# The end of the first attention layer and the last layer's statistics and projection, merged into one stage

## The edit

The new function `attend_and_project` does in one block what `attend` "a2" and `project` "p3" did in two. The projection's tiles run two groups behind the attention's: in round t the attention handles group t while the tiles of group t-2 are projected, three before and four after the normalisation (ACT) and the next group's sums (PE). The last round has two tiles' worth of drain. The sums have one set of four PSUM banks in place of two, so that PE can start the sums of group t+1 only when ACT has normalised group t. The addition of the residual moves from PE (one matmul of three) to DVE (`m + h`). The copy of the transposed tile out of PSUM moves from DVE to ACT. "g3" and its end, and all stages ahead of "a2", are unchanged.

```diff
--- before.py
+++ after.py
+def attend_and_project(nc, k, tag, bias, gamma, beta, ptag, load_weights, outputs, att):
...
+        psY = es.enter_context(nc.psum_tensor(tag + "psY", [P, NK, 2, D], F32))
+        pj = Projection(nc, k, ptag, s, es, outputs, None, att=att, self_score=True)
+        block = es.enter_context(nc.Block())
...
+        def tiles_of(t):
+
+            return range((t - 2) * G, (t - 1) * G if t < NG + 1 else NT + 2) if t >= 2 else range(0)
...
+        @block.tensor
+        def _(pe):
+            def biased(t):
+                pe.wait_ge(S["t"], t + 1)
+                reach(pe, S["n"], t)
+                for n in range(NK):
+                    two = slice(2 * n, min(2 * n + 2, G))
+                    w = two.stop - two.start
+                    to = psY[:, n, 0:w, :].rearrange("p g d -> p (g d)")
+                    nc.tensor.matmul(to, k.ident[:, :], wide(m[:, t % 2, two, :]), start=True, stop=False)
+                    nc.tensor.matmul(to, k.ones[0:1, :], wide(bias_row[0:1, 0:w, :]), start=False, stop=True
+                                     ).then_inc(S["y"], 1)
+
+            def project_tile(n):
+                if n < NT:
+                    pj.turn(pe, n)
+                if 1 <= n <= NT:
+                    pj.multiply(pe, n - 1)
+
+            pe.wait_ge(S["row"], 64)
+            biased(0)
+            for t in range(NG + 2):
+                at = tiles_of(t)
+                if t == 2:
+                    pe.wait_ge(pj.S["w"], 16 * 4)
+                    pe.wait_ge(pj.S["fold"], 6)
+                for n in at[:3]:
+                    project_tile(n)
+                if t + 1 < NG:
+                    biased(t + 1)
+                for n in at[3:]:
+                    project_tile(n)
+
+        @block.scalar
+        def _(a):
+            def residual(t):
+                reach(a, S["t"], t - 1)
+                for g in range(G):
+                    n = t * G + g
+                    ins = nc.scalar.activation(h[:, t % 2, g, :], k.x[:, n, :], ACT.Relu, bias=k.shift[:, n:n + 1],
+                                               scale=k.rstd[:, n:n + 1])
+                ins.then_inc(S["h"], 1)
+
+            def project_tile(n):
+                if n < NT:
+                    pj.work(a, n)
+                if 1 <= n <= NT:
+                    pj.copy(a, n - 1, scalar=True)
+                if n >= 2:
+                    pj.evacuate(a, n - 2)
+
+            def normed(t):
+                a.wait_ge(S["sh"], t + 1)
+                reach(a, S["gm"], t - 1)
+                reach(a, S["x"], t - 1)
+                for g in range(G):
+                    ins = nc.scalar.activation(y[:, t % 2, g, :], psY[:, g // 2, g % 2, :], ACT.Identity,
+                                               bias=shf[:, t % 2, g:g + 1], scale=rst[:, t % 2, g:g + 1])
+                ins.then_inc(S["n"], 1)
+
+            residual(0)
+            residual(1)
+            for t in range(NG + 2):
+                at = tiles_of(t)
+                if t < NG:
+                    a.wait_ge(S["ep"], t + 1)
+                    nc.scalar.activation(std[:, t % 2, :], var[:, t % 2, :], ACT.Sqrt).then_inc(S["sq"], 1)
+                for n in at[:3]:
+                    project_tile(n)
+                if t < NG:
+                    normed(t)
+                for n in at[3:]:
+                    project_tile(n)
+                if t + 2 < NG:
+                    residual(t + 2)
+                if 1 <= t <= NG:
+                    pj.root(a, t - 1)
+
+        @block.vector
+        def _(v):
+            nc.vector.tensor_scalar(rden[:, :, :], sums[:, :, :, CH], 1e-16, None, ALU.add).then_inc(S["d"], 1)
+            v.wait_ge(S["d"], 1)
+            nc.vector.reciprocal(rden[:, :, :], rden[:, :, :]).then_inc(S["d"], 1)
+            v.wait_ge(S["d"], 2)
+
+            def mean(t):
+                reach(v, S["y"], (t - 1) * NK)
+                nc.vector.tensor_tensor(by_head(m[:, t % 2]), sums[:, group(t), :, 0:CH],
+                                        rden[:, group(t), :].unsqueeze(3).broadcast_to([P, G, H, CH]), ALU.mult
+                                        ).then_inc(S["m"], 1)
+                v.wait_ge(S["m"], t + 1)
+                v.wait_ge(S["h"], t + 1)
+                nc.vector.tensor_tensor(m[:, t % 2], m[:, t % 2], h[:, t % 2], ALU.add).then_inc(S["t"], 1)
+
+            def moments(t):
+                for g in range(G):
+                    if g % 2 == 0:
+                        v.wait_ge(S["y"], t * NK + g // 2 + 1)
+                    ins = nc.vector.bn_stats(raw[:, g, :], psY[:, g // 2, g % 2, :])
+                ins.then_inc(S["sa"], 1)
+                v.wait_ge(S["sa"], t + 1)
+                for g in range(G):
+                    ins = nc.vector.bn_aggr(mv[:, t % 2, g, :], raw[:, g, :])
+                ins.then_inc(S["ag"], 1)
+                v.wait_ge(S["ag"], t + 1)
+                nc.vector.tensor_scalar(var[:, t % 2, :], mv[:, t % 2, :, 1], EPS, None, ALU.add).then_inc(S["ep"], 1)
+
+            def scale(t):
+                v.wait_ge(S["sq"], t + 1)
+                nc.vector.reciprocal(rst[:, t % 2, :], std[:, t % 2, :]).then_inc(S["ag2"], 1)
+                v.wait_ge(S["ag2"], t + 1)
+                nc.vector.scalar_tensor_tensor(out=shf[:, t % 2, :], in0=mv[:, t % 2, :, 0], scalar=-1.0,
+                                               in1=rst[:, t % 2, :], op0=ALU.mult, op1=ALU.mult).then_inc(S["sh"], 1)
+
+            def finish(t):
+                v.wait_ge(S["n"], t + 1)
+                yt, xt = y[:, t % 2], k.x[:, group(t), :]
+                nc.vector.tensor_tensor(yt, yt, each(gamma_row), ALU.mult).then_inc(S["gm"], 1)
+                nc.vector.tensor_tensor(xt, xt, each(beta_row), ALU.add).then_inc(S["u"], 1)
+                v.wait_ge(S["u"], t + 1)
+                v.wait_ge(S["gm"], t + 1)
+                nc.vector.tensor_tensor(xt, xt, yt, ALU.add).then_inc(S["x"], 1)
+
+            mean(0)
+            v.wait_ge(S["row"], 64)
+            pj.fold(v)
+            for t in range(NG + 3):
+                if t < NG:
+                    moments(t)
+                if 2 <= t < NG + 2:
+                    pj.norm(v, t - 2)
+                if t + 1 < NG:
+                    mean(t + 1)
+                if t < NG:
+                    scale(t)
+                if 1 <= t <= NG:
+                    finish(t - 1)
+                if t >= 3:
+                    pj.keep(v, t - 3)
+                if 1 <= t <= NG:
+                    v.wait_ge(S["x"], t)
+                    pj.moments(v, t - 1)
+            pj.scores(v)
...
-        for layer in (2, 3):
-            g = {n[7:]: a for n, a in ins.items() if n.startswith(f"L{layer}_")}
-            last = layer == 3
-            if last:
-                project(nc, k, "p3", by_heads("L3_gnn_W"), 2, [(k.sender_rows, 0, TW)], None,
-                        att=(g["att_src"], g["att_dst"]), self_score=True)
-            with nc.sbuf_tensor(f"acc{layer}", [P, NT, TW + (H if last else 0)], F32) as k.acc:
-                gat(nc, k, f"g{layer}", edge=not last, own=last)
-                attend(nc, k, f"a{layer}", g["bias"], g["gamma"], g["beta"], own=last, out=out if last else None)
+        with nc.sbuf_tensor("acc2", [P, NT, TW], F32) as k.acc:
+            gat(nc, k, "g2", edge=True, own=False)
+            attend_and_project(nc, k, "a2", ins["L2_gnn_bias"], ins["L2_gnn_gamma"], ins["L2_gnn_beta"], "p3",
+                               by_heads("L3_gnn_W"), [(k.sender_rows, 0, TW)],
+                               (ins["L3_gnn_att_src"], ins["L3_gnn_att_dst"]))
+        with nc.sbuf_tensor("acc3", [P, NT, TW + H], F32) as k.acc:
+            gat(nc, k, "g3", edge=False, own=True)
+            attend(nc, k, "a3", ins["L3_gnn_bias"], ins["L3_gnn_gamma"], ins["L3_gnn_beta"], own=True, out=out)
```

More of the change, by code:

```diff
@@ L2342, in _, with sb, group, by_head @@
             v.wait_ge(S["x"], NG)
+def attend_and_project(nc, k, tag, bias, gamma, beta, ptag, load_weights, outputs, att):
+    names = ["row", "h", "d", "m", "t", "y", "sa", "ag", "ep", "sq", "sh", "n", "u", "x", "ag2", "gm"]
+    es, s = scope(nc, [tag + n for n in names] + [ptag + n for n in Projection.names])
+    with es:
+        S = {n: s[tag + n] for n in names}
+        def sb(name, shape):
+            return es.enter_context(nc.sbuf_tensor(tag + name, shape, F32))
+        NK = (G + 1) // 2
+        bias_row = sb("bias", [1, 2, D])
+        gamma_row = sb("gamma", [P, D])
+        beta_row = sb("beta", [P, D])
+        rden = sb("rden", [P, NT, H])
+        m = sb("m", [P, 2, G, D])
+        h = sb("h", [P, 2, G, D])
+        y = sb("y", [P, 2, G, D])
+        raw = sb("raw", [P, G, 6])
+        mv = sb("mv", [P, 2, G, 2])
+        var = sb("var", [P, 2, G])
+        std = sb("std", [P, 2, G])
+        rst = sb("rst", [P, 2, G])
+        shf = sb("shf", [P, 2, G])
+        psY = es.enter_context(nc.psum_tensor(tag + "psY", [P, NK, 2, D], F32))
```

(23 more changed lines are left out.)

## What the kernel has to compute

```python
# end of layer 2
h = out.reshape(n, HEADS * C) + bias        # out = edge sums / softmax denominator
y = x + h                                   # x = relu(layernorm(residual stream))
mu, var = mean(y, -1), var(y, -1)
y = (y - mu) * rsqrt(var + LN_EPS) * gamma + beta
# the residual stream adds y; then layer 3 begins
x = relu(layernorm(stream))
xl = (x @ W).reshape(n, H, C)               # 256 x 256
a_src = einsum('nhc,hc->nh', xl, att_src)   # folded into 24 more columns of W
a_dst = einsum('nhc,hc->nh', xl, att_dst)
```

## Where the time went without the edit

| | |
|---|---|
| time, median of 3 | 5692.59 us |
| the profiled execution: its time | 5689.27 us |
| the profiled execution: its span | 5687.5 us |
| PE busy | 4139.0 us (73%) |
| DVE busy | 3990.3 us (70%) |
| ACT busy | 3120.7 us (55%) |
| POOL busy | 3418.2 us (60%) |
| mean granted TensorE clock | 0.853 of full |
| the two stages that the change merges | from 4217.4 us to about 4410.7 us of the span |

### Profiler output for the unedited kernel

The page is one execution under the profiler, slowest core; times in us unless marked ns, Lnnn a source line. Parts: engine busy times, 40 slices in busy tenths (PEclk is TensorE's granted clock), DMA queues, the critical chain, the costliest instruction groups (busy, mean ns, idle before and its releaser), DMA issues. The chain is left out here.

```text
span 5687.5 us, 90391 instructions
## 1 busy us (share of the span) xinstructions
PE 4139.0 (73%) x22227; PEld 3183.1 (56%) x22228; DVE 3990.3 (70%) x8362; ACT 3120.7 (55%) x8998; POOL 3418.2 (60%) x3592
## 2 busy tenths in 40 slices
PE   4799999999876666666665666666667566666666
PEld 2577777777664555555554555555544455555552
DVE  4688888888755333333356888888876788888887
ACT  3799999999725444444444444444444344444441
POOL 2466666666402777777732777777730777777760
PEclk8899999999977888888877787788788787888887
DMA  7444333334313545555433555555521555555542
GB/s 255 105 94 93 93 93 93 95 93 94 82 34 92 135 134 136 135 134 134 130 106 105 142 142 142 141 142 142 142 59 44 144 140 140 140 140 140 140 117 94
DMA packets 677754, 676.61 MB, mean 119 GB/s; under 512 B 457142, under 2 KB 546135, under 8 KB 675851
## 3 DMA queue, kind: packets, MB, share of 16 engines
q0 software_dynamic: 173552, 491.76, 31.0%
q1 hardware_dynamic: 363791, 153.85, 10.2%
q10 hardware_dynamic: 140316, 29.88, 2.5%
HBM read 616.96 MB, written 57.70 MB: 119 GB/s over the span
## 5 line engine op out<-in xcount | busy, mean ns | idle before, releaser
L869 POOL DMA_INDIRECT g1rows<-rows,g1idx x880 | 832.2, 946 | 550.5 <-DMA g1idx<-src_of 282.8
L1103 POOL DMA_INDIRECT c0rows<-rows,c0idx x880 | 861.3, 979 | 483.1 <-issue 344.3
L1852 POOL DMA_INDIRECT g3rows<-sender_rows,g3idx x880 | 838.1, 952 | 500.9 <-issue 258.6
L1852 POOL DMA_INDIRECT g2rows<-sender_rows,g2idx x880 | 840.4, 955 | 397.5 <-issue 261.1
L1132 ACT ACTIVATE c0z<-c0rows,c0sh 128x128 f32<-128x128 f32 x2640 | 792.3, 388 | 0.0
L990 DVE TENSOR_TENSOR acc<-acc,g1psA 128x258 f32 x660 | 279.7, 424 | 721.4 <-PE g1psA L895 562.1
L898 PE MATMUL g1psA<-g1rows,g1sel 128*128 128x129 f32 x2640 | 473.0, 347 | 357.8 <-DMA g1rows<-rows,g1idx 321.1
L1886 PE MATMUL g3psA<-g3rows,g3sel 128*128 128x136 f32 x2640 | 464.4, 339 | 326.6 <-DVE g3rows L2083 243.3
L1886 PE MATMUL g2psA<-g2rows,g2sel 128*128 128x132 f32 x2640 | 460.4, 339 | 322.6 <-DVE g2rows L2083 245.4
L898 PEld LDWEIGHTS g1psA<-g1rows,g1sel 128*128 128x128 f32 x2640 | 454.1, 258 | 401.4 <-issue 350.9
L1886 PEld LDWEIGHTS g3psA<-g3rows,g3sel 128*128 128x128 f32 x2640 | 424.1, 240 | 350.7 <-issue 231.2
(11 more groups left out here) (439 smaller groups left out, 8658.5 us busy)
## 6 DMA issues: line engine op xcount, KB each, us to landing
g2bc<-dst_rows SPq DMA_DIRECT2D x55, 512.0 KB, 4.0
g3bc<-dst_rows SPq DMA_DIRECT2D x55, 512.0 KB, 4.0
g1f<-in_edge_attr SPq DMA_DIRECT2D x103, 256.0 KB, 3.6
c0rows<-rows,c0idx POOLq DMA_INDIRECT x880, 2.8
g1rows<-rows,g1idx POOLq DMA_INDIRECT x880
g2rows<-sender_rows,g2idx POOLq DMA_INDIRECT x880
g3rows<-sender_rows,g3idx POOLq DMA_INDIRECT x880
rbf_steps<-prep_extra POOLq DMA_DIRECT2D x7, 1024.0 KB, 9.0
```

The source lines that it names most:

```text
L869: g.indirect_dma_start(rows[b][:, u, 0:D], None, k.table, bass.IndirectOffsetOnAxis(ap=idx[b][:, u:u + 1], axis=0)).then_inc(r_sem[b], 16)
L1103: g.indirect_dma_start(rows[b][:, m, place(n), :], None, k.table, bass.IndirectOffsetOnAxis(ap=idx[b][:, 4 * m + n:4 * m + n + 1], axis=0) ...
L1852: g.indirect_dma_start(rows[b][:, u, 0:TW], None, k.sender_rows, bass.IndirectOffsetOnAxis(ap=idx[b][:, u:u + 1], axis=0)).then_inc(gas[b] ...
```

## Timing with the edit

The kernel needs nearly the same time, 0.45% more.

| | us |
|---|---|
| before, median of 8 | 5693.06 (5686.93 to 5700.13) |
| after, median of 8 | 5719.12 (5715.37 to 5723.73) |
| ratio, 95% interval | 1.0045 (1.0034 to 1.0056) |
| profiled execution before: time, span | 5689.27, 5687.5 |
| profiled execution after: time, span | 5717.8, 5716.0 |

A forecast was written before the change was run, and what follows sets the result against it. No engine bounds the old stages; merged rounds stay a serial chain of 25.0 us. Terms of about 26, 18, 19, 75, 21.5 and 27 give 187 us against 193, so 5686 us, range 5670 to 5705.

The forecast's parts named there:

- the sums at 8.6 us a group: Merged stage on PE: mean and bias matmuls of one group of seven tiles, 60.5/7 = 8.6 us.
- the chain: One full round of the merged loop as serial steps from sums to normalising: 25.0 us, against 27.6 before.
- the four later tiles: In each merged round, the four later projection tiles up to their last evacuation: about 4.1 us.
- the rest: Round's other steps: residual 3.5, roots and small DVE steps 0.9, DVE mean and addition 4.0, shift 0.4, normalising 3.5 us.
- the first group normalised: Start of the merged stage up to its first normalised group: about 26 us.
- the short rounds: Two short rounds of the merged stage, after the first group is normalised: 18 and 19 us.
- three full rounds: Three full rounds of the merged stage, after the short ones: 75 us together.
- the next: The merged stage's one round without residual, after the three full ones: 21.5 us.
- the end: Last eleven tiles and two drains of the merged stage: some 27 us.
- The slower ending that was named: PE, pausing twice a round, falls to low clock: 4 us more in seven rounds, about 5714 us; slower: chance 0.15.
- The faster ending that was named: Sums keep full clock, nearer 7 us, and later tiles run ahead: about 5674 us; over 0.2% faster: chance 0.32.

## Review

### Why the prediction was wrong

The forecast was 5686 us, 6 us less than before, in a range of 5670 to 5705; measured were 5719.12 us, 26 us more.

**Main cause.** The change takes the residual's matmul out of the sums that TensorE makes for each group of seven tiles, so that every second matmul of the stream, the bias, has one row (it contracts over one partition). In that stream TensorE's granted clock stays at 0.50 of full, or falls there within 1 to 2.5 us, though TensorE is busy without a gap, and the sums of a group take 12.0 to 14.4 us. With the bias put on 128 rows and multiplied by the identity, and nothing else changed, the kernel took 5671.9 us, 47 us less than the changed kernel's 5719.1. With 127 of the 128 rows zero and the matrix of ones kept it took 5666.1 us, so neither the values nor the switch of the stationary operand did it. With the move of the addition to DVE alone, stages not merged, the kernel before went from 5693.7 to 5720.6 us, at 0.50 throughout the sums.

A smaller part isn't clock. At full clock a pair (mean and bias of two tiles) takes 2.08 us with a one-row bias and 1.72 us with 128 rows, as the weight load between a one-row and a 128-row matmul doesn't run ahead. From the first start to the end, the seven groups' sums took about 93 us in the changed kernel and about 51 us with the bias on 128 rows. Over 24.5 pairs the longer pairs are some 9 us of these 42, an estimate from the two pair times; the clock is the rest. How one row holds the clock down stays open: no run has the longer pairs without the one row.

**The step that failed: the sums at 8.6 us a group.** The prediction took the mean and bias rows of before (31.3 + 29.2 us) and divided them by seven groups. This carries the clock of the old stream, in which one matmul of three had one row, over into a new one, in which every second has. The two rows took 96.7 us in the new stream, 13.8 us a group. With the bias on 128 rows they took 59.9 us (30.8 + 29.1), the 8.6 us a group of the forecast. In a full round the chain was forecast at 25.0 us and took 30.9: sums 12.0 for 8.6; the four later tiles 6.1 for 4.1, as the first two of them still ran at the low clock the sums had left; the rest 12.8 for 12.3. Summed over the stage, it was 225.7 us against the 187 forecast: 30.6 to the first group normalised (26 forecast), 23.4 and 23.9 for the short rounds (18 and 19), 94.2 for three full rounds (75), 25.8 for the next (21.5), 27.8 for the end (27).

**The slower ending that was named had the wrong trigger.** It put 5714 us on PE pausing twice a round and so falling to the low clock in the sums and tiles; a slower ending had a chance of 15%. The low clock there was right, and that 5714 lies near the measured 5719 is in part luck. The pauses alone don't do it: with 128 rows the same order has the same pauses, the clock is back after about 3 us of sums, and rounds take 22.8 to 24.8 us. They add to it while the bias has one row: merged, but with three matmuls a pair, the kernel took 5710.2 us, 16.5 us more than before, and the clock, once lost in the sums, took 13 us to come back.

**What was right: the chain of the round.** One set of banks, and ACT waiting behind the sums for transposes (11.35 us in the trace), make each round a serial chain. With the bias on 128 rows, the chain comes out at 22.8 to 24.8 us, near the 25.0 reckoned, and the merge gains: 5671.9 us, or 12.4 us below the unmerged kernel with the same 128-row bias (5684.3). The faster ending that was named, 5674 us if the sums kept the full clock, lies close to this, though most groups' sums still began at the low clock there.

**Six microseconds came back elsewhere.** The stage grew by 32.4 us in the profile, the span by 28.5. The start of the stage was 2.4 us later (4219.8 for 4217.4), and the last attention stage, whose code is the same, was 6 us shorter. That stage in the kernel before, then in the changed one:

```profile
5558.20:5680.10 121.90, 86.36 (x168) 30.45 (x168) 100.16 (x163) 26.73 (x58) 0.00 (x0) 0.78 0.32 102
```

```profile
5592.50:5708.20 115.70, 80.20 (x168) 28.93 (x168) 100.03 (x163) 26.61 (x58) 0.00 (x0) 0.81 0.33 107
```

Its granted clock was 0.81 in place of 0.78. The same 5 to 6 us were missing in the profiles of both merged kernels with the 128-row bias (116.5 us each), and in none with the residual on TensorE (121.5) or with separate stages (121.6 to 121.9). Why is not settled; one profile of each doesn't tell a rule from chance. So part of what the merge gained with 128 rows can lie there: in the profiles the span went from 5683.8 us unmerged to 5667.4 merged, 16.4 us, of which the merged stages gave 12.9 (189.4 to 176.5).

### What to carry to other kernels

Before a matmul is taken out of a stream, look at what is left: if half of it has one row, as here, price the rest at the low clock too, and read the granted clock of the stretch, not the engine's busy share. Where a vector has to be added by a matmul, spreading it over all 128 partitions cost nothing on TensorE here: it kept the clock up, and made the pairs shorter even at full clock. And where one set of banks makes sums and normalisation take turns, the sums stand on the path at full length in every round, so any loss of clock is paid each time.

### What the runs showed of the hardware

The granted clock of TensorE did not follow its busy time alone. Three streams of matmuls, of the same width and without pauses, differed in how many of them had one row. None of two: 2.4 GHz after 3 to 3.5 us of sums. One of three: held from 4236.2 to 4256.7 us at 1.00 in the kernel before, but regained only after some 13 and 15 us in two groups of the merged kernel with the residual on TensorE. One of two: at 0.50 for all of the 42.9 us (4227.0 to 4269.9) in which TensorE was busy without a gap in the unmerged kernel with the addition moved, and down to it within 1 to 2.5 us when the changed kernel's sums began at full clock.

The Trainium skill, page "TensorE: Matmul & The Clock Gate", section "What's actually happening", has the clock set by how busy TensorE has recently been. Here the profile has TensorE busy for 20.00 of 20 us at the low clock, so the measurement differs, and it decides: busy time as the profile counts it was not enough.

The same page, section "Why this matters for your kernels", says that a matmul with 32 rows takes as long as one with 128. The trace agrees for one row within a stream: in the changed kernel's timeline, at the low clock, the matmul with one row took 2.00 us from start to start (4334.23 to 4336.23), and so did the one with 128 rows behind it (4336.23 to 4338.23). But both are longer than in a stream with 128 rows throughout, which the sentence of the page doesn't tell: 1.84 us at the low clock (4228.45 to 4230.29 with the bias on 128 rows) and 0.86 us for 1.03 to 1.05 at full clock. So one row costs its neighbours both clock and time to load their weights.
